# Shared expert's hidden tiles split without VectorE and multiplied down early; routed tiles enter the down pipeline sooner; the last down products start on the high part

## The diff under test

The 2 shared tiles no longer pass VectorE: ScalarE takes the high part straight from `a_t` at steps 3 and 4, GpSimd alone the low part of all 512 columns (after the routing weights are ready), and their down products come at step 14. Routed tiles are weighed from step 14, counted from the first routed tile. The last tile's low part is VectorE's alone, all 512 columns. The down products of the last 4 tiles wait for the high part only, and for the low part before their third matmul. For the second sequence, the copy of the experts' input goes ahead of `keep_x2`, and half step 11 ahead of the logits. The turn of the routing weights stays at step 13, and `a_t` has 15 buffers in place of 16.

```diff
@@ -44,14 +44,16 @@
 AFTER = 1
 SPLIT = 12
 NF = 3
-ROUTED = 15
-LATE = 15
+ROUTED = 14
+SHARED, SHARED_DOWN = 2, 14
+LATE = 14
 X2T_AT = 4
 HIGH, LOW, DOWN = 1, 2, 4
 NA = ROUTED + 1
 NT = 5
 TWICE = (3, 9, 10)
 HS = 208
+ENDING = 4
 NH = 5
 LOWS = (3, 1, 1, 6, 1, 4)
 EPS = 1e-5
@@ -271,10 +273,15 @@
 
         def weighed(p):
 
-
-            return max(p + AFTER, ROUTED + p * CATCH_UP[0] // CATCH_UP[1])
-
-        STEPS = range(weighed(NC - 1) + DOWN + 1)
+            if p < SC:
+                return SHARED + p
+            return max(p + AFTER, ROUTED + (p - SC) * CATCH_UP[0] // CATCH_UP[1])
+
+        def downed(p):
+
+            return SHARED_DOWN if p < SC else weighed(p) + DOWN
+
+        STEPS = range(downed(NC - 1) + 1)
 
         def due(e, after):
 
@@ -283,7 +290,7 @@
         def splits_at(e):
 
             return [i for i in range(EARLY, NC)
-                    if e == max(i - AHEAD, weighed(i - NW) + DOWN + 1 if i >= NW else 0)]
+                    if e == max(i - AHEAD, downed(i - NW) + 1 if i >= NW else 0)]
 
 
 
@@ -425,16 +432,20 @@
             tree()
 
             def hidden_low(q):
+                if q == 0:
+                    pool.wait_ge(rw_ready, 1)
                 pool.wait_ge(hhi_ready, q + 1)
                 if q >= NH:
                     pool.wait_ge(down_done, q - NH + 1)
-                pool.tensor_tensor(h_lo[q % NH][:, 0:HS], h_t[q % NT][:, 0:HS], h_hi[q % NH][:, 0:HS].bitcast(F32), ALU.subtract).then_inc(lop_ready, 1)
+                h, own = (a_t[q], slice(0, TB)) if q < SC else (h_t[q % NT], slice(0, HS))
+                pool.tensor_tensor(h_lo[q % NH][:, own], h[:, own], h_hi[q % NH][:, own].bitcast(F32), ALU.subtract).then_inc(lop_ready, 1)
 
             for e in STEPS:
                 for i in splits_at(e):
                     low_part(i)
                 for p in due(e, LOW):
-                    hidden_low(p)
+                    if p < NC - 1:
+                        hidden_low(p)
 
         @block.scalar
         def _(act):
@@ -574,8 +585,8 @@
                 if i < 7:
                     high_parts(1)
                 if i == 9:
+                    experts_high(1)
                     keep_x2(1)
-                    experts_high(1)
                 if i == 10:
                     score_sigmoid()
 
@@ -593,10 +604,13 @@
                         act.wait_ge(half_a, HALVES - 1 + f)
                     act.activation(s_t[f % 2], gate_ps[f % NF][:, :], ACT.Silu).then_inc(s_ready, 1)
                 for p in due(e, HIGH):
-                    act.wait_ge(h_ready, p + 1)
+                    if p < SC:
+                        act.wait_ge(half_a, SPLIT + p + 1)
+                    else:
+                        act.wait_ge(h_ready, p - SC + 1)
                     if p >= NH:
                         act.wait_ge(down_done, p - NH + 1)
-                    act.activation(h_hi[p % NH][:, :], h_t[p % NT], ACT.Copy).then_inc(hhi_ready, 1)
+                    act.activation(h_hi[p % NH][:, :], a_t[p] if p < SC else h_t[p % NT], ACT.Copy).then_inc(hhi_ready, 1)
                 if e == X2T_AT + 1:
                     act.wait_ge(x2T_ready, 1)
                     act.activation(x2T, x2_ps[:, :], ACT.Copy).then_inc(x2T_copied, 1)
@@ -848,8 +862,10 @@
                 elif e < NC:
                     dve.wait_ge(up_ready, f + 1)
                     dve.wait_ge(s_ready, f + 1)
-                    if e >= NA:
-                        dve.wait_ge(h_ready, e - NA + 1)
+                    if e >= NA + SC:
+                        dve.wait_ge(h_ready, e - NA - SC + 1)
+                    elif e >= NA:
+                        dve.wait_ge(lop_ready, e - NA + 1)
                     tt(a_t[e % NA], up_ps[f % NF][:, :], s_t[f % 2], ALU.mult).then_inc(a_ready, 1)
 
             def late(e):
@@ -892,7 +908,8 @@
                 dve.wait_ge(hhi_ready, q + 1)
                 if q >= NH:
                     dve.wait_ge(down_done, q - NH + 1)
-                tt(h_lo[q % NH][:, HS:TB], h_t[q % NT][:, HS:TB], h_hi[q % NH][:, HS:TB].bitcast(F32), ALU.subtract).then_inc(lov_ready, 1)
+                own = slice(HS if q < NC - 1 else 0, TB)
+                tt(h_lo[q % NH][:, own], h_t[q % NT][:, own], h_hi[q % NH][:, own].bitcast(F32), ALU.subtract).then_inc(lov_ready, 1)
 
             for e in STEPS:
                 f = e - SPLIT
@@ -900,20 +917,20 @@
                     hidden(e)
                 take(routing, (e > 0) + (e in TWICE))
                 for p in due(e, LOW):
-                    hidden_low(p)
+                    if p >= SC:
+                        hidden_low(p)
                 for p in due(e, 0):
+                    if p < SC:
+                        continue
                     if p < SPLIT:
                         dve.wait_ge(half_a, SPLIT + p + 1)
                     else:
                         dve.wait_ge(a_ready, p - SPLIT + 1)
-                    if p >= NT:
+                    if p >= NT + SC:
                         dve.wait_ge(lop_ready, p - NT + 1)
-                        dve.wait_ge(lov_ready, p - NT + 1)
-                    if p < SC:
-                        dve.tensor_copy(h_t[p % NT], a_t[p % NA]).then_inc(h_ready, 1)
-                    else:
-                        dve.wait_ge(rwT_ready, 1)
-                        tt(h_t[p % NT], a_t[p % NA], rw_ps[:, :], ALU.mult).then_inc(h_ready, 1)
+                        dve.wait_ge(lov_ready, p - NT - SC + 1)
+                    dve.wait_ge(rwT_ready, 1)
+                    tt(h_t[p % NT], a_t[p % NA], rw_ps[:, :], ALU.mult).then_inc(h_ready, 1)
                 if late(e):
                     hidden(e)
             dve.wait_ge(down_done, NC)
@@ -1181,9 +1198,8 @@
             out_of(3)
             half_steps(5, 10)
             experts_input(1)
-            half_step(10)
+            half_steps(10, SPLIT)
             logits_of(1)
-            half_step(11)
 
             for e in STEPS:
                 f = e - SPLIT
@@ -1204,17 +1220,30 @@
                     for t in range(BT):
                         ins = pe.transpose(x2_ps[:, t * P:t * P + P], x2[:, t, :], ident)
                     ins.then_inc(x2T_ready, 1)
-                if e == ROUTED - 2:
+                if e == ROUTED - 1:
 
                     pe.wait_ge(rw_ready, 1)
                     pe.wait_ge(x2T_copied, 1)
                     for t in range(BT):
                         ins = pe.transpose(rw_ps[:, t * P:t * P + P], rw[:, t, :, :].rearrange("p r e -> p (r e)"), ident)
                     ins.then_inc(rwT_ready, 1)
-                for p in due(e, DOWN):
-                    pe.wait_ge(lop_ready, p + 1)
-                    pe.wait_ge(lov_ready, p + 1)
-                    three(down_ps[:, :], w_of(2, p), h_hi[p % NH][:, :], h_lo[p % NH][:, :], p == 0, p == NC - 1).then_inc(down_done, 1)
+                for p in [p for p in range(NC) if downed(p) == e]:
+                    wk, hi, lo = w_of(2, p), h_hi[p % NH][:, :], h_lo[p % NH][:, :]
+                    if p >= NC - ENDING:
+                        pe.wait_ge(hhi_ready, p + 1)
+                    else:
+                        pe.wait_ge(lop_ready, p + 1)
+                        if p >= SC:
+                            pe.wait_ge(lov_ready, p - SC + 1)
+                    if p == 0:
+                        pe.wait_ge(half_a, last_half(HALVES, (3,)) + 1)
+                    pe.matmul(down_ps[:, :], wk[0], hi, start=p == 0, stop=False)
+                    pe.matmul(down_ps[:, :], wk[1], hi, start=False, stop=False)
+                    if p >= NC - ENDING:
+                        pe.wait_ge(lov_ready, p - SC + 1)
+                        if p < NC - 1:
+                            pe.wait_ge(lop_ready, p + 1)
+                    pe.matmul(down_ps[:, :], wk[0], lo, start=False, stop=p == NC - 1).then_inc(down_done, 1)
 
 
 # ---- launch: the sequences are shared out, two to a core; the parameters go to each ----
```

## The program it belongs to

```python
x = x + bidirectional_mamba(layernorm(x), ...)     # 16 sequences x 256 tokens x 128 channels
h = layernorm(x)                                   # here the change begins
logits = h @ gate_w.T                              # 64 experts
rw = route(sigmoid(logits), gate_bias)             # best 4 of 8 groups, best 8 experts, weights x 2.5
expert_out = (silu(h @ Wg.T) * (h @ Wu.T)) @ Wd.T  # all 64 experts, 88 hidden channels each
routed = sum_e rw[:, e] * expert_out[e]
shared = (silu(h @ Sg.T) * (h @ Su.T)) @ Sd.T      # 176 hidden channels, no routing weight
out = x + routed + shared
```

## Baseline

| what | value |
| --- | --- |
| time, median of 3 runs | 142.70 us (142.48 to 142.87) |
| profiled execution | its own time 142.68 us, span 140.9 us on the slowest core; the cores 139.1 to 140.9 us |
| granted TensorE clock, by core | 0.994 to 1.000 |
| TensorE matmul busy | 133.5 us (95%), 715 matmuls |
| VectorE busy | 118.1 us (84%) |
| ScalarE busy | 96.4 us (68%) |
| GpSimd busy | 95.9 us (68%) |
| chain that ended last | PE 72%, DVE 13%, issue 4%, POOL 4%, ACT 3% |

### Profiler output for the unedited kernel

The page is one execution under the profiler, slowest core; times in us unless marked ns, Lnnn a source line. Parts: engine busy times, 40 slices in busy tenths (PEclk is TensorE's granted clock), DMA queues, the critical chain, the costliest instruction groups (busy, mean ns, idle before and its releaser), DMA issues.

```text
span 140.9 us, 2592 instructions; the slowest of 8 cores (139.1 to 140.9 us)
## 1 busy us (share of the span) xinstructions
PE 133.5 (95%) x715; PEld 109.8 (78%) x715; DVE 118.1 (84%) x275; ACT 96.4 (68%) x201; POOL 95.9 (68%) x139
## 2 busy tenths in 40 slices
PE   5989999999999899899999999999999999999990
PEld 4656777888998799588878888888888888888850
DVE  2673699779668359969999999999999999999962
ACT  0449894286576965577988885977797689766520
POOL 4449465747696870087669999879878978784340
PEclk9999999999999999999999999999999999999999
DMA  4876703400743430006105425233213000000002
GB/s 86 172 224 157 308 15 110 110 3 19 194 126 112 125 103 0 0 10 189 27 0 137 117 88 149 74 112 111 62 58 112 0 0 0 0 2 5 2 2 74
DMA packets 5633, 11.26 MB, mean 80 GB/s; under 512 B 882, under 2 KB 2418, under 8 KB 5618
## 3 DMA queue, kind: packets, MB, share of 16 engines
q1 hardware_dynamic: 4768, 10.04, 25.5%
q10 hardware_dynamic: 850, 1.05, 2.5%
HBM read 10.82 MB, written 0.26 MB: 79 GB/s over the span
## 4 chain that ended last, share of the span: by engine, by line
PE 72%; DVE 13%; issue 4%; POOL 4%; ACT 3%; POOLq 1%; DVEq 0%; ACTq 0%
PE bank L966 17%; PE bank L968 16%; PE bank L967 16%; PE bank L931 4%; PE bank L977 4%; PE bank L978 4%; DVE arena L748 3%; POOL arena L421 2%; DVE arena L916 2%; PE bank L1071 2%; DVE arena L853 1%; POOL h_lo L431 1%; PE bank L1062 1%; PE bank L1007 1%; ACT L556 1%
## 5 line engine op out<-in xcount | busy, mean ns | idle before, releaser
L369 POOL TENSOR_TENSOR w_lo<-w_stage,w_hi 128x384 fp32r<-128x384 f32 x46 | 47.4, 1042 | 23.5 <-ACT w_hi L463 22.5
L966 PE MATMUL bank<-x_hi,w_hi 128*128 128x512 f32 (+1 forms) x116 | 41.3, 356 | 0.7 <-DVE arena L748 0.7
L968 PE MATMUL bank<-x_lo,w_hi 128*128 128x512 f32 (+1 forms) x116 | 40.1, 345 | 0.0
L967 PE MATMUL bank<-x_hi,w_lo 128*128 128x512 f32 (+1 forms) x116 | 40.0, 345 | 0.0
L599 ACT ACTIVATE h_hi<-arena 128x512 fp32r<-128x512 f32 x46 | 28.6, 633 | 13.7 <-DVE arena L916 11.0
L431 POOL TENSOR_TENSOR h_lo<-arena,h_hi 128x208 fp32r<-128x208 f32 x46 | 31.4, 693 | 7.3 <-ACT h_hi L599 7.1
L916 DVE TENSOR_TENSOR arena<-arena,bank 128x512 f32<-128x512 f32 x44 | 28.7, 675 | 0.0
L895 DVE TENSOR_TENSOR h_lo<-arena,h_hi 128x304 fp32r<-128x304 f32 x46 | 28.2, 637 | 0.3 <-ACT h_hi L599 0.3
L966 PEld LDWEIGHTS bank<-x_hi,w_hi 128*128 128x128 f32 x116 | 21.9, 189 | 4.7 <-issue 1.6
L853 DVE TENSOR_TENSOR arena<-bank,arena 128x512 f32<-128x512 f32 x34 | 23.1, 679 | 1.4 <-PE bank L968 1.4
L968 PEld LDWEIGHTS bank<-x_lo,w_hi 128*128 128x128 f32 x116 | 21.9, 189 | 2.7
(11 more groups left out here) (149 smaller groups left out, 163.8 us busy)
## 6 DMA issues: line engine op xcount, KB each, us to landing
w_stage<-in_wall SPq DMA_DIRECT2D x23, 384.0 KB, 3.8
arena<-in_wc SPq DMA_DIRECT2D x2, 192.0 KB, 6.6
arena<-in_wc ACTq DMA_DIRECT2D x1, 384.0 KB, 8.2
arena<-in_wc ACTq DMA_DIRECT2D x1, 256.0 KB, 7.2
arena<-in_x SPq DMA_DIRECT2D x1, 128.0 KB, 3.3
arena<-in_x ACTq DMA_DIRECT2D x1, 128.0 KB, 3.6
arena<-in_wc ACTq DMA_DIRECT2D x1, 128.0 KB, 6.0
arena<-in_mo SPq DMA_DIRECT2D x2, 64.0 KB, 6.0
```

Source lines behind the costliest of these rows:

```text
L369: pool.tensor_tensor(w_lo[:, at], staged(i), w_hi[:, at].bitcast(F32), ALU.subtract).then_inc(wlo_ready, 1)
L966: pe.matmul(o, wk[0], hi, start=first, stop=False)
L967: pe.matmul(o, wk[1], hi, start=False, stop=False)
L968: return pe.matmul(o, wk[0], lo, start=False, stop=final)
```

## Timing with the edit

Run time went down by 0.75%.

The changed kernel took 141.54 us (median of 4 runs, 141.04 to 141.69) against 142.61 us for the kernel before (4 runs beside them): ratio 0.9925, 95% interval 0.9901 to 0.9948. That is 1.07 us or 0.75% faster. The profiled execution took 141.55 us, its longest span is 139.8 us.

What follows compares the result with a forecast made beforehand. It took TensorE's matmuls to bound the kernel from about 60 to 134 us, with gains only where TensorE waits: 142.7 - 0.9 (the end) = 141.8 us, nothing counted before 60 us; 141.2 to 142.5 us in 8 of 10 cases.

Steps and rivals of the forecast that it cites:

- The end gives 0.9 us: Last three down products: 0.77 us of waiting, plus about 0.1 us within the last tile, counted as 0.9 us gained.
- The cause of the waiting is VectorE's lag: At the end: TensorE's 0.77 us of waiting comes from VectorE taking up the last up product's tile late.
- VectorE lags 1.4 us behind the last up product, and its lag should vanish: Last up product: final matmul starts at 131.73, VectorE takes the tile up at 133.51, some 1.4 us late; should vanish.
- What clears it is two copies and two low parts less on VectorE, over 1.5 us, and a catch-up that ends seven tiles sooner: VectorE's lag: over 1.5 us less work, estimated from 0.68 us for 512 columns, plus the earlier catch-up end clear it.
- The last high part is there in time: Last tile's down product: with VectorE's lag gone, its high part is ready in time; part of the 0.9 us.
- From 60 to 134 us TensorE issues without a pause, moving work there gives nothing: About 60 to 134 us: TensorE never pauses, VectorE is always busy, matmul count is unchanged, so moving work gives nothing.
- Nothing ahead of 60 us; perhaps 0.1 to 0.3 us lost to ScalarE: Before 60 us: VectorE's routing sets the pace, no gain; two 0.6 us high parts may delay a silu 0.1-0.3 us.
- The two low parts on GpSimd take about 1.4 us each and fit: Shared tiles' low parts on GpSimd: about 1.4 us each, estimated from 1042 ns for 384 columns, done before step 14.
- The way to a slower kernel: stalls around step 14: Step 14: GpSimd's wide low parts and doubled VectorE work meet the weight splits; TensorE stalls over 1 us, giving 143.3 us.

## Looking back

### Why the prediction was right in size, and where it missed

It forecast 141.8 us, 0.9 us less; measured were 141.54 us and 1.07 us less (ratio 0.9925, interval 0.9901 to 0.9948).

**The main cause.** The kernel is bound by TensorE's matmuls from step 14 on (the third tile at the full 512 columns), and what it lost were waits. In the kernel before, its last seven down products took 5.65 us where 4.76 us is the pace of 0.68 us each; in the changed kernel hardly a wait is left: 330 matmuls from step 14 on take 74.71 us on every core, against 75.80 us, with the granted clock at 1.00 in both. Of these 1.10 us, 0.89 us come from the end and 0.21 us from the part ahead of it, most of it a pause near 73 us. At the end two things work together. Down products that begin on the high part, with the last low part on VectorE alone, are worth 0.55 us, and routed tiles that enter the pipeline sooner, so that VectorE is no longer late, bring the rest. Taking the shared tiles from VectorE makes room for that sooner entry: without it the same schedule and ending win about 0.54 us of the 1.10 us.

**"The end gives 0.9 us."** Right: 0.77 us before the last tile and about 0.1 us within it were read from the timeline, 0.89 us came back.

**"The cause of the waiting is VectorE's lag."** Only a smaller part of it. With the new ending and the routed tiles on their old steps, VectorE was 1.50 to 1.55 us late and the last seven down products lost only 0.23 to 0.28 us. With the lag gone and the old ending put back, the last six lost 0.55 us: 4.63 us in place of 4.08 us. Either cure alone leaves a wait, and the way of the last tile through its low part weighs more than the lag.

**"VectorE lags 1.4 us behind the last up product, and its lag should vanish."** Right: 1.36 to 1.44 us before, 0.04 to 0.05 us after.

**"What clears it is two copies and two low parts less on VectorE, over 1.5 us, and a catch-up that ends seven tiles sooner."** Here a step failed: taking the work from VectorE is neither enough for it nor needed. With the shared tiles off VectorE but the routed tiles on their old steps, VectorE was still 1.50 to 1.55 us late, on cores whose clock was at 0.81 for 7 us. With the routed tiles sooner and the shared tiles still on VectorE it was 0.05 us late at full clock. The timeline of the kernel before shows why (the last matmul of an up product, then VectorE on that tile, in steps 25 and 41; then VectorE in step 44):

```profile
84.13 0.39 PE L968 MATMUL bank<-x_lo,w_hi 128*128 128x512 f32 x1
...
88.54 0.68 DVE L853 TENSOR_TENSOR arena<-bank,arena 128x512 f32<-128x512 f32 x1
...
122.21 0.39 PE L968 MATMUL bank<-x_lo,w_hi 128*128 128x512 f32 x1
...
126.40 0.68 DVE L853 TENSOR_TENSOR arena<-bank,arena 128x512 f32<-128x512 f32 x1
...
131.93 0.68 DVE L853 TENSOR_TENSOR arena<-bank,arena 128x512 f32<-128x512 f32 x1
```

VectorE is 88.54 - 84.52 = 4.02 us late in step 25, 126.40 - 122.60 = 3.80 us in step 41 and 1.39 us in step 45, the last. In the catch-up, with three down products in two steps, it keeps pace with TensorE and hardly more. The backlog is there by step 19, 3.50 us in this timeline, and goes only when one tile goes down in a step: VectorE then takes 1.58 us a step, from 131.93 to 133.51, and TensorE 2.04 us. So what matters is how many such steps are left. In the kernel with the shared tiles still on VectorE it was later still, by about 5 us in step 20, and the longer row of such steps cleared that too.

**"The last high part is there in time."** Right, and only the new ending makes that enough: the last down product starts at 135.98 us, while its low part is done at 136.17 us.

**"From 60 to 134 us TensorE issues without a pause, moving work there gives nothing."** Missed by 0.21 us. TensorE waited for the low part of weight tile 21, whose slot was held by the shared tile's late down product. And the sooner schedule needs VectorE's freed time: with the schedule and the ending but the shared tiles on VectorE, the part ahead of the last up product was 71.18 us in place of 70.62 us. That is where the work taken from VectorE pays: 0.57 us, most of it in the early steps of the catch-up, and none at the end. Here the prediction was lucky. It put this work into the change to clear the lag; without what it gives elsewhere, the change would have won some 0.54 us and not 0.9 us.

**"Nothing ahead of 60 us; perhaps 0.1 to 0.3 us lost to ScalarE."** The first half is right, the second did not come: the two stretches ahead of step 14 last 12.8 and 3.74 us in both kernels, on all cores. The half step ahead of the logits fills TensorE's 0.60 us wait and moves nothing: the wait for VectorE just before the first full tile grew from 0.37 to 0.77 us instead.

**"The two low parts on GpSimd take about 1.4 us each and fit."** They fit; they took 2.16 us together, about 1.1 us each, and ended 0.5 us before TensorE's first down product. An estimate from the weight parts' time per column was too high.

**"The way to a slower kernel: stalls around step 14."** It did not come in the changed kernel. A small form of it, 0.57 us, is what the schedule costs when the shared tiles stay on VectorE; TensorE then waits for VectorE and not for the weight splits.

### What to carry to other kernels

Where the bounding engine pauses only at the end, look at how late the engine that feeds it is behind the last product: a catch-up that ends some steps earlier repays a backlog, even when the feeding engine is shown as busy all the time in both. Clearing the backlog is not yet a gain: the sooner schedule alone left the stretch from step 14 at 75.83 us, against 75.80 us. Let the last products begin on the operands that are ready and wait for the rest before the matmul that needs it. Giving the last small step to one engine instead of two was part of the same edit here, and what it is worth by itself is not shown. Work that is moved from an engine pays where that engine is short just then, so each part of a change wants its own run: here one part was without use unless the other had made room for it.

### What the runs showed of the hardware

**A low clock hides a backlog.** On one chip the granted clock was 0.81 for 6 to 15 us from 67 to 70 us on. In the kernel with the shared tiles off VectorE and the routed tiles on their old steps, VectorE's delay at the very end, 50 us later, was 1.5 us on the cores with 7 us of it and 0.3 us on those with 15 us. A change that removes a backlog then measures as nothing: on cores with 15 us at 0.81, this kernel takes 76.79 to 76.84 us from step 14 on and the changed kernel, on another chip, 76.80 to 76.81 us. The Trainium skill, "TensorE: Matmul & The Clock Gate", Part 1, describes a limit at 13/16 of the clock that takes the whole die; the 0.81 agrees with 13/16, but in the second profile of the changed kernel cores 0 and 1 ran at a mean clock of 0.980 and cores 2 and 3, of the same die, at 1.000.

**How often the clock falls differs between kernels that do the same matmuls.** On one chip some cores had a mean clock of 0.98 in seven of seven executions of the kernel before, in two of four of the changed kernel, and in none of four of the kernel with schedule and ending but the shared tiles on VectorE. The last two have medians of 142.06 and 142.05 us, though the second is 0.57 us longer in the stretch at full clock. Why it falls in one and not in the other is not shown, but two times can be compared only with the clocks beside them.

**VectorE and GpSimd hold each other up where both read SBUF.** The low part of 304 columns on VectorE, which reads two SBUF tiles, took 456 to 465 ns in the changed kernel's trace in the seven cases in which GpSimd stood idle. Of all 43 the median is 601 ns and the longest 1281 ns, and every one over 466 ns ran beside a GpSimd instruction, though four beside a busy GpSimd took no longer than 458 ns. GpSimd's 208 columns took 542 to 563 ns in the seven cases without VectorE's low part beside them and up to 843 ns with it. VectorE's product that reads PSUM and one SBUF tile took 676 to 692 ns in all of its 34 instances in the trace of before. The Trainium skill, "SBUF — State Buffer", section "Who interferes with whom", says that a VectorE instruction with two SBUF inputs contends with a GpSimd instruction that reads SBUF and one with a single SBUF input does not; the trace agrees, but for the four that were not held up.
